# Local attention in a four-layer transformer: another order for ScalarE within a tile

## The chip, the cores and the metric

One core of a Trainium2 chip runs the whole network in one launch. The metric is device time in microseconds (us). The engines are TensorE (PE, with its weight loads PEld), VectorE (DVE), ScalarE (ACT), GpSimd (POOL) and SyncE (SP, which only issues DMAs here). Each takes its own instructions in the order in which they are written, and waits on semaphores for the others.

## The reference, cut to what matters

Four blocks (attention, feed-forward, each with residual and layer norm) work on 4 sequences of 1024 tokens with 128 features. The change lies in the last block's second half, a transformer of 6 layers; each has a local attention and a gated feed-forward:

```python
def attn_layer(x, Wqkv, qs, ksc, Wo):       # 16 heads of 64
    q, k, v = split(x @ Wqkv)               # x: half of its features taken from the token before
    q, k = l2norm(q) * qs, l2norm(k) * ksc
    q = q * cos * scale + rotate_half(q) * sin * scale
    k = k * cos * inv + rotate_half(k) * sin * inv
    out = local_attention(q, k, v)          # windows of 32; keys of the own and the previous window
    return out @ Wo
...
    sim = einsum('bhwie,bhwje->bhwij', bq, bk2) * QK_SCALE   # masked
    attn = softmax(sim, -1)
    out = einsum('bhwij,bhwje->bhwie', attn, bv2)
...
for i in range(6):
    x = attn_layer(shift_tokens(x), ...) + x
    x = ffn_layer(shift_tokens(x), ...) + x
```

## The kernel before, in words

`local_attention` (L2193) works on tiles of 128 tokens, 32 tiles a layer, as a software pipeline. In `body(t)` the engines finish tile t, prepare the keys and queries of tile t + 1 and project tile t + 2; tile t + 3 is shifted. The loop of 22 tiles in the middle is unrolled by two; the first two and the last six bodies are written out. Nothing plans the order but the order of the calls in each engine's `body`.

The steps of one tile, with the engine of each:

- *Shift*: TensorE transposes the loaded slot into PSUM bank `p_x[1]` (L2348), ScalarE copies it to `sT` (`shifted`, L2577).
- *Projections* 0 to 5 (TensorE, L2358): 0 and 1 give the halves of the keys, 2 and 3 those of the queries, 4 and 5 those of the values. They use two PSUM banks in turn, `p_w[0]` and `p_w[1]`; projection 1 of a tile waits for the copy of the values of the tile before (`s_vc`), projections 2 to 5 for VectorE's rotations 0 to 3 (`s_mul`).
- *Squares* 0 to 3 (ScalarE, `squares`, L2583) of projections 0 to 3, for the norms. VectorE's `rotate` n (L2473) waits for square n; it multiplies the projection with the tables, GpSimd adds the two products (`add`).
- *Norms*: VectorE sums the squares (`norms`), GpSimd takes the power -1/2, VectorE scales the keys (`scale_keys`, L2500), GpSimd the queries (`scale_queries`).
- *Turns*: TensorE transposes keys, queries, probabilities and mixed values (`turn`, L2360), four times 128 x 128 into `p_x[0]`, then four into `p_x[1]`. ScalarE copies each bank (`clean`, L2573). `fill` makes TensorE wait until the use before of that bank has been copied out; `USES` (L2234) is the order of the uses: bank 1 is used by shift, probabilities, keys, queries, mixed values, bank 0 by probabilities, keys, queries, mixed values and the output.
- *Scores* (TensorE, L2375), then VectorE's `centre` (L2508): the maxima and the differences, per head half. ScalarE's `exponentials` (L2597) wait for each difference (`s_sub`).
- *Mix* (TensorE, L2399) multiplies probabilities and values, `normalise` (VectorE), `turn_mixed`, `out_project` (TensorE, L2420), `result` (VectorE).

SP loads the slots, stores the results and copies the values into windows by 16 DMAs a tile (L2283, L2296).

TensorE's `body` runs: projections 0 and 1, shift, turn probabilities, turn keys, projection 2, turn queries, mix, projection 3, scores, turn mixed, projection 4, output, projection 5. ScalarE's runs: squares 0 and 1, shifted copy, two exponentials, copies of probabilities, keys and queries, squares 2 and 3, copies of the mixed values, two copies of values. In the last two bodies of a layer there is no tile t + 2 and so no square and no copy of values; the shifted copy ends one body earlier.

Of the kernel before, what the change touches and what calls it, by code (L numbers as in the profile page):

```python
# [2192 lines left out]
def local_attention(nc, g, layer):  # L2193
# [3 lines left out]
    with Phase(nc, "loc") as ph:  # L2197
# [42 lines left out]
        def use(b, name, tile):  # L2240

            if isinstance(tile, int) and tile < LEAD[name]:
                return BEFORE[b].index((name, tile))
            t = tile - LEAD[name]
            sofar = sum(len(uses(b, i)) for i in range(t)) if isinstance(t, int) else t * len(USES[b])
            return sofar + (len(BEFORE[b]) + uses(b, t).index(name))

        def first(t):
            return isinstance(t, int) and t == 0
# [5 lines left out]
        def loop(eng, prologue, body):  # L2255

            prologue()
            body(0, 0)
            body(1, 1)
            with eng.Fori(0, NT // 2 - 4) as it:  # L2260
                for u in range(2):
                    body(it * 2 + (2 + u), u)
            for t in range(NT - 6, NT):
                body(t, t & 1)

        def more(t, n):
            return not isinstance(t, int) or t + n < NT

        with nc.Block() as block:
# [301 lines left out]
            @block.scalar  # L2571
            def _(act):
                def clean(b, name, t, to):  # L2573
                    act.wait_ge(s_full[b], use(b, name, t) + 1)
                    act.activation(to, p_x[b][:].rearrange("p (a k) -> p a k", k=P), ACT.Copy).then_inc(s_clean[b], 1)  # L2575

                def shifted(t, s):  # L2577
                    if not isinstance(t, int) or t > 1:
                        act.wait_ge(s_w, (t - 1) * HALVES)
                    act.wait_ge(s_full[1], use(1, "SH", t) + 1)  # L2580
                    act.activation(sT[:, s, :], p_x[1][:, 0:P], ACT.Copy).then_inc(s_clean[1], 1)

                def squares(t, n):  # L2583
                    act.wait_ge(s_w, t * HALVES + (n + 1))
                    if not first(t):
                        act.wait_ge(s_red, t * 4 - 3 + n)
                    act.activation(square[:, ORDER[n]].rearrange("p h d -> p (h d)"), p_w[n % 2][:], ACT.Square)\  # L2587
                       .then_inc(s_sq, 1)

                def values(t, s, n):  # L2590
                    act.wait_ge(s_w, t * HALVES + (n + 1))
                    if not isinstance(t, int) or t > 1:
                        act.wait_ge(s_own[s], (t >> 1) * OWN)
                        act.wait_ge(s_cross[s], (t >> 1) * CROSS)
                    act.activation(v[:, s, n - 4, :], p_w[n % 2][:], ACT.Copy).then_inc(s_vc, 1)  # L2595

                def exponentials(t):  # L2597
                    if not first(t):
                        act.wait_ge(s_full[1], use(1, "PT", t - 1) + 1)
                        act.wait_ge(s_sum, t)  # L2600
                    for h in range(2):
                        act.wait_ge(s_sub, t * 2 + (h + 1))
                        act.activation(probs[:, :, h, :], diff[:, h], ACT.Exp).then_inc(s_exp, 1)  # L2603

                def keep_probs(t):
                    if not first(t):
                        act.wait_ge(s_pv, t)
                    for b in range(2):
                        clean(b, "PT", t, pT[:, 4 * b:4 * b + 4, :])

                def keep_keys(t, s):
                    if not first(t):
                        act.wait_ge(s_kp, t)
                    if not isinstance(t, int) or t > 1:
                        act.wait_ge(s_s, t - 1)
                    for b in range(2):
                        clean(b, "KT", t, kT[:, s, 4 * b:4 * b + 4, WINDOW:WINDOW + P])

                def keep_queries(t):
                    if not first(t):  # L2620
                        act.wait_ge(s_s, t)
                    for b in range(2):
                        clean(b, "QT", t, qT[:, 4 * b:4 * b + 4, :])

                def keep_mixed(t, b):
                    if b == 0 and not first(t):
                        act.wait_ge(s_full[0], use(0, "Y", t - 1) + 1)
                    clean(b, "OT", t, oT[:, 4 * b:4 * b + 4, :])

                def prologue():  # L2630
                    shifted(0, 0)
                    shifted(1, 1)
                    for n in range(4):
                        squares(0, n)
                    values(0, 0, 4)
                    values(0, 0, 5)
                    squares(1, 0)
                    squares(1, 1)
                    keep_keys(0, 0)
                    squares(1, 2)  # L2640
                    keep_queries(0)
                    squares(1, 3)
                    values(1, 1, 4)
                    shifted(2, 0)
                    values(1, 1, 5)

                def body(t, s):
                    if more(t, 2):
                        squares(t + 2, 0)
                        squares(t + 2, 1)  # L2650
                    if more(t, 3):
                        shifted(t + 3, 1 - s)
                    exponentials(t)
                    keep_probs(t)
                    if more(t, 1):
                        keep_keys(t + 1, 1 - s)
                        keep_queries(t + 1)
                    if more(t, 2):
                        squares(t + 2, 2)
                        squares(t + 2, 3)  # L2660
                    keep_mixed(t, 0)
                    keep_mixed(t, 1)
                    if more(t, 2):
                        values(t + 2, s, 4)
                        values(t + 2, s, 5)

                loop(act, prologue, body)

            @block.gpsimd
# [484 lines left out]
```

## Time and profile before

| | |
|---|---|
| time, median of 3 runs | 7527.09 us (7513.84 to 7544.21) |
| the profiled execution's own time | 7524.32 us |
| its span, first to last instruction | 7522.5 us |
| busy: TensorE, VectorE, ScalarE, GpSimd | 6083.1, 4899.4, 3517.6, 3068.4 us |
| exponentials (L2603) | 384 instructions, mean 630 ns |
| squares (L2587) | 768 instructions, mean 599 ns |

The local attention runs from about 3215 us to 7375 us of the span, in six stretches, with the gated feed-forward between them. The busy times are sums over the whole span, and matmuls are pipelined, so a busy TensorE need not be at its peak. What counts for a change in one stage is the chain of waits in that stage.

### The profile page before, as it was taken

To read this page: it belongs to the slowest core of one execution; us is meant where nothing else is said; L and a number is where in the kernel's file an instruction comes from. 1 tells how busy PE (TensorE), PEld (TensorE's weight loads), DVE (VectorE), ACT (ScalarE), POOL (GpSimd) and SP (SyncE) were. 2 spreads that over 40 slices of the span, in tenths; PEclk is the share of its full clock that TensorE was granted. 3 is DMA by queue.
4 is the path that set the end of the run, shared out by engine and by line. 5 is a ranking of instruction groups with operands and counts; after the bars stand their busy time and mean duration, and the time that the engine had idled before them with its cause. 6 is when DMAs were issued, how large, how long until landed. Compare 5 with 4: busy or idle time off the path is not lost. (4 is left out here: it accounts for less than half of the span.)

```text
span 7522.5 us, 223906 instructions
## 1 busy us (share of the span) xinstructions
PE 6083.1 (81%) x85514; PEld 4069.2 (54%) x85514; DVE 4899.4 (65%) x8518; ACT 3517.6 (47%) x5724; POOL 3068.4 (41%) x1935
## 2 busy tenths in 40 slices
PE   7999999645987786678868886887788778878885
PEld 4666666424765554445545554555456445545653
DVE  4888886354124544568747875786688668757774
ACT  4888886312334442245434543554354445534452
POOL 0000000000000001378737873785577468837772
PEclk8999998767998986889989998999999999999998
DMA  4000000000000000032222222222222222222222
GB/s 136 19 18 19 17 19 23 5 0 23 0 4 6 2 2 5 10 81 67 66 57 65 67 64 59 64 68 67 55 68 64 65 57 69 66 56 67 65 64 56
DMA packets 383168, 335.62 MB, mean 45 GB/s; under 512 B 175527, under 2 KB 270026, under 8 KB 381642
## 3 DMA queue, kind: packets, MB, share of 16 engines
q1 hardware_dynamic: 382794, 330.40, 17.5%
q8 instruction: 264, 4.33, 0.3%
q14 instruction: 110, 0.90, 0.0%
HBM read 79.26 MB, written 50.34 MB: 17 GB/s over the span
## 5 line engine op out<-in xcount | busy, mean ns | idle before, releaser
L2358 PE MATMUL loc_p_w<-layer_wqkv,loc_sT 128*128 128x512 f32 x2304 | 1212.5, 636 | 13.0 <-DVE loc_part L2485 12.5
L2682 POOL TENSOR_TENSOR loc_rnorm<-loc_floor,minus_half 128x16 f32<-128x16 f32 x384 | 1117.4, 2910 | 213.3 <-DVE loc_floor L2498 189.8
L2674 POOL TENSOR_TENSOR loc_rot<-loc_rot,loc_part 128x512 f32<-128x512 f32 x768 | 975.9, 1282 | 486.8 <-DVE loc_part L2485 486.6
L2483 DVE TENSOR_TENSOR loc_rot<-loc_p_w,layer_table 128x512 f32<-128x512 f32 x768 | 526.6, 686 | 669.2 <-ACT loc_square L2587 630.9
L496 DVE CUSTOM_DVE_ANT_0 att_biased<-att_p_s,time_bias 128x1024 f32<-128x1024 f32 x512 | 625.4, 1222 | 176.1 <-PE att_p_s L428 99.3
L546 ACT ACTIVATE att_probs<-att_biased,att_least 128x1024 f32<-128x1024 f32 x512 | 590.6, 1153 | 177.9 <-DVE att_least L496 168.7
L2587 ACT ACTIVATE loc_square<-loc_p_w 128x512 f32<-128x512 f32 x768 | 460.1, 599 | 448.7 <-PE loc_p_w L2358 448.7
L437 PE MATMUL att_p_t<-ident,att_probs 128*128 128x128 f32 x4096 | 564.7, 275 | 26.9 <-DVE att_pT L504 14.9
L437 PEld LDWEIGHTS att_p_t<-ident,att_probs 128*128 128x128 f32 x4096 | 468.8, 141 | 168.7 <-issue 59.3
L2358 PEld LDWEIGHTS loc_p_w<-layer_wqkv,loc_sT 128*128 128x128 f32 x2304 | 378.7, 198 | 277.8 <-ACT loc_v L2595 121.5
L2485 DVE TENSOR_TENSOR loc_part<-loc_p_w,layer_table 128x512 f32<-128x512 f32 x768 | 521.7, 679 | 0.0
L2364 PE MATMUL loc_p_x<-ident,loc_probs 128*128 128x128 f32 x1536 | 225.6, 293 | 355.9 <-ACT loc_probs L2603 353.0
L2689 POOL TENSOR_TENSOR loc_qn<-loc_rot,loc_rnorm 128x1024 f32<-128x1024 f32 x192 | 488.2, 2543 | 35.0 <-POOL loc_rnorm L2682 31.3
L2492 DVE TENSOR_REDUCE loc_power<-loc_square 128x8 f32<-128x512 f32 x768 | 476.9, 662 | 0.0
L583 POOL COPY att_v<-v_all 128x64 f32 (+1 forms) x64 | 15.1, 237 | 1124.9 <-PE att_p_o L449 1124.9
L2425 PEld LDWEIGHTS loc_p_x<-layer_wo,loc_oT 128*128 128x128 f32 x3072 | 367.1, 196 | 151.0 <-ACT loc_oT L2575 151.0
L2595 ACT ACTIVATE loc_v<-loc_p_w 128x512 f32<-128x512 f32 x384 | 229.5, 598 | 466.4 <-PE loc_p_w L2358 466.4
L2364 PEld LDWEIGHTS loc_p_x<-ident,loc_probs 128*128 128x128 f32 x1536 | 177.4, 148 | 463.4 <-issue 362.2
L2575 ACT ACTIVATE loc_oT<-loc_p_x 128x512 f32<-128x512 f32 x384 | 209.0, 595 | 464.9 <-PE loc_p_x L2364 464.9
L2425 PE MATMUL loc_p_x<-layer_wo,loc_oT 128*128 128x128 f32 x3072 | 402.9, 286 | 9.5 <-ACT loc_oT L2575 9.5
L504 DVE COPY att_pT<-att_p_t 128x512 f32<-128x512 f32 x512 | 351.0, 686 | 2.7 <-PE att_p_t L437 2.7
L2411 PE MATMUL loc_p_o<-loc_vw,loc_pT 64*32 64x64 f32 x24576 | 309.6, 226 | 44.4 <-issue 39.3
(412 smaller groups left out, 12199.3 us busy)
## 6 DMA issues: line engine op xcount, KB each, us to landing
loc_vw<-loc_v SPq DMA_DIRECT2D x3060, 64.0 KB, 2.0
loc_slot<-mirror SPq DMA_DIRECT2D x384, 32.0 KB, 1.7
mirror<-x_tok SPq DMA_DIRECT2D x192, 64.0 KB
gff_slot<-mirror SPq DMA_DIRECT2D x96, 128.0 KB, 2.5
mirror<-x_tok SPq DMA_DIRECT2D x48, 256.0 KB, 2.3
layer_wqkv<-in_L_ffn_Wqkv SPq DMA_DIRECT2D x7, 1536.0 KB, 8.0
q_terms<-prj_parts SPq DMA_DIRECT2D x24, 384.0 KB, 3.2
att_q<-q_terms SPq DMA_DIRECT2D x64, 144.0 KB
```

The lines of the kernel that those rows point to most:

```text
L437: mm = pe.transpose(p_t[n][:, j * P:(j + 1) * P], probs[:, t % 2, kt * P:(kt + 1) * P], g.ident[:])
L496: dve.tensor_tensor_reduce(biased[:, t % 2, :], p_s[t % 2][:], g.time_bias[:, TB - 1 - t:TB - 1 - t + SEQ], 1.0, -NEG, ALU.add, ALU.min, l ...
L546: act.activation(probs[:, t % 2, :], biased[:, t % 2, :], ACT.Exp, bias=least[:, t % 2:t % 2 + 1], scale=-1.0)\
L2358: pe.matmul(p_w[n % 2][:], sT[:, s, :], wqkv[:, m * CH:(m + 1) * CH], start=True, stop=True).then_inc(s_w, 1)
L2425: mm = pe.matmul(p_x[0][:, 0:D], oT[:, pair, :], wo[:, pair, :], start=(pair == 0), stop=(pair == PAIRS - 1))
L2483: dve.tensor_tensor(rot[:, m], x, cos.to_broadcast([P, HH, LOCAL_DH]), ALU.mult)
L2485: dve.tensor_tensor(part[:, m].rearrange("p h (a d) -> p h a d", a=2), swapped, sin.rearrange("p b (a d) -> p b a d", a=2).to_broadcast([P ...
L2492: dve.tensor_reduce(power[:, m * HH:(m + 1) * HH], square[:, m], AX.X, ALU.add).then_inc(s_red, 1)
L2587: act.activation(square[:, ORDER[n]].rearrange("p h d -> p (h d)"), p_w[n % 2][:], ACT.Square)\
L2674: pool.tensor_tensor(rot[:, m], rot[:, m], part[:, m], ALU.add).then_inc(s_add, 1)
L2682: pool.tensor_tensor(rnorm[:, half], floor_[:, half], g.minus_half[:, 0:LOCAL_HEADS], ALU.pow).then_inc(s_pow, 1)
L2689: pool.tensor_tensor(qn[:], rot[:, 0:2].rearrange("p a h d -> p (a h) d"), across(rnorm[:, 0:LOCAL_HEADS], LOCAL_DH), ALU.mult).then_inc(s ...
```

## The change

Only ScalarE's `body` changes. The exponentials of tile t come ahead of squares 0 and 1 of tile t + 2 and ahead of the shifted copy of tile t + 3, and square 2 of tile t + 2 stands between the copies of the keys and of the queries of tile t + 1.

```diff
                 def body(t, s):
+                    exponentials(t)
                     if more(t, 2):
                         squares(t + 2, 0)
                         squares(t + 2, 1)
                     if more(t, 3):
                         shifted(t + 3, 1 - s)
-                    exponentials(t)
                     keep_probs(t)
                     if more(t, 1):
                         keep_keys(t + 1, 1 - s)
+                    if more(t, 2):
+                        squares(t + 2, 2)
+                    if more(t, 1):
                         keep_queries(t + 1)
                     if more(t, 2):
-                        squares(t + 2, 2)
                         squares(t + 2, 3)
                     keep_mixed(t, 0)
                     keep_mixed(t, 1)
```

No instruction is added or removed, and no wait inside a step changes.

## Rows read from the trace of the kernel before

**Rows 1.** Busy us (instructions) of PE, PEld, DVE, ACT, POOL; PEclk, DMA share, GB/s
```profile
3322.00:3753.00 431.00, 375.19 (x7667) 253.60 (x7666) 345.16 (x582) 220.41 (x414) 347.12 (x195) 0.97 0.28 67
...
4745.00:5171.00 426.00, 370.34 (x7669) 249.08 (x7667) 343.86 (x579) 218.86 (x413) 347.31 (x194) 0.99 0.28 67
...
6887.00:7314.00 427.00, 375.48 (x7635) 254.99 (x7632) 336.11 (x567) 214.42 (x401) 340.46 (x190) 0.96 0.28 65
```
**Rows 2.** Waits: who for whom, us in total, times, longest
```profile
PE loc_p_x L2364 <- ACT loc_probs L2603: 353.0, 186, 1.9
```
**Rows 3.** Timeline of one tile: start, length, instruction, idle before and its releaser
```profile
4903.52 0.60 ACT L2595 ACTIVATE loc_v<-loc_p_w 128x512 f32<-128x512 f32 x1 [2.06 <-PE loc_p_w L2358]
...
4904.17 0.30 PEld L2358 LDWEIGHTS loc_p_w<-layer_wqkv,loc_sT 128*128 128x128 f32 x2 [0.66 <-ACT loc_v L2595]
...
4905.14 0.27 PE L2348 MATMUL loc_p_x<-ident,loc_slot 128*128 128x128 f32 x1
4905.42 0.60 ACT L2587 ACTIVATE loc_square<-loc_p_w 128x512 f32<-128x512 f32 x1 [0.35 <-PE loc_p_w L2358]
4905.45 0.69 DVE L2483 TENSOR_TENSOR loc_rot<-loc_p_w,layer_table 128x512 f32<-128x512 f32 x1 [0.54 <-ACT loc_square L2587]
4905.91 0.27 ACT L2581 ACTIVATE loc_sT<-loc_p_x 128x128 f32<-128x128 f32 x1
...
4906.07 1.15 ACT L2603 ACTIVATE loc_probs<-loc_diff 128x512 f32<-128x512 f32 x2
...
4907.35 1.09 PE L2364 MATMUL loc_p_x<-ident,loc_probs 128*128 128x128 f32 x8 [1.94 <-ACT loc_probs L2603]
...
4908.03 1.09 ACT L2575 ACTIVATE loc_pT<-loc_p_x 128x512 f32<-128x512 f32 x2 [0.82 <-PE loc_p_x L2364]
...
4908.68 1.15 PE L2364 MATMUL loc_p_x<-ident,loc_kn 128*128 128x128 f32 x8 [0.25 <-ACT loc_pT L2575]
...
4909.66 1.02 PE L2358 MATMUL loc_p_w<-layer_wqkv,loc_sT 128*128 128x512 f32 x2
...
4911.16 1.09 ACT L2575 ACTIVATE loc_qT<-loc_p_x 128x512 f32<-128x512 f32 x2 [0.70 <-PE loc_p_x L2364]
...
4912.13 0.60 ACT L2587 ACTIVATE loc_square<-loc_p_w 128x512 f32<-128x512 f32 x1
...
4913.03 0.69 DVE L2483 TENSOR_TENSOR loc_rot<-loc_p_w,layer_table 128x512 f32<-128x512 f32 x1 [2.23 <-ACT loc_square L2587]
...
4913.99 0.59 PE L2384 MATMUL loc_p_s<-layer_mask,layer_ident 128*128 x2
...
4920.77 0.60 ACT L2595 ACTIVATE loc_v<-loc_p_w 128x512 f32<-128x512 f32 x1 [2.07 <-PE loc_p_w L2358]
...
4921.42 0.30 PEld L2358 LDWEIGHTS loc_p_w<-layer_wqkv,loc_sT 128*128 128x128 f32 x2 [0.66 <-ACT loc_v L2595]
```
**Rows 4.** Timeline, ScalarE in a layer's last body but one
```profile
4501.35 0.60 ACT L2595 ACTIVATE loc_v<-loc_p_w 128x512 f32<-128x512 f32 x1 [2.27 <-PE loc_p_w L2358]
...
4501.85 1.14 ACT L2603 ACTIVATE loc_probs<-loc_diff 128x512 f32<-128x512 f32 x2
```
**Rows 5.** Timeline, VectorE's second difference of the tile of rows 3
```profile
4920.55 0.69 DVE L2517 TENSOR_TENSOR loc_diff<-loc_p_s,loc_top 128x512 f32<-128x512 f32 x1
```
**Rows 6.** Timeline, SP's queue in the same tile
```profile
4915.18 1.16 SPq L2302 DMA_DIRECT2D loc_vw<-loc_v  x2
4921.40 0.51 SPq L2292 DMA_DIRECT2D loc_vw<-loc_v  x1
```
**Rows 7.** Timeline of a longer tile: the transposes of its and the next tile's probabilities
```profile
4836.75 1.09 PE L2364 MATMUL loc_p_x<-ident,loc_probs 128*128 128x128 f32 x8 [1.93 <-ACT loc_probs L2603]
...
4855.59 1.09 PE L2364 MATMUL loc_p_x<-ident,loc_probs 128*128 128x128 f32 x8 [1.94 <-ACT loc_probs L2603]
```
**Rows 8.** Busy times and granted clock, as rows 1, of one us in that tile
```profile
4839.00:4840.00 1.00, 1.00 (x5) 0.83 (x4) 0.88 (x2) 0.74 (x2) 0.23 (x1) 0.50 0.52 121
```
**Rows 9.** One line's instructions: durations min/median/max in ns, first and last start
```profile
L2581 ACT ACT_TABLE_LOAD  x6: 1283/1283/1283, 3215.2 to 6770.3; - x6
```

## The prediction

> **What bounds the kernel now.** I read the granted clock and busy shares of the local attention first [rows 1]: in its steady stretches TensorE is busy 375.2 of 431 us (87%), VectorE 345.2 and GpSimd 347.1 (80% each), ScalarE 220.4 (51%). TensorE is the bound, and the question is which wait breaks its chain. The list of waits has one of size: the transposes of the probabilities wait for ScalarE's exponentials, 353.0 us in 186 times, 1.90 each, in every tile but a layer's last [rows 2].
>
> Then one clean tile in order of time [rows 3]; I write its times as us after 4900. ScalarE's last copy of values runs from 3.52 to 4.12 and lets the second projection's weights in at 4.17; the next tile's come in at 21.42, so the period is 17.25. ScalarE then idles, squares, idles, squares (5.42), copies the shifted slot (5.91) and only now starts the exponentials (6.07 to 7.22). TensorE had nothing to do after the slot's transpose (5.14, 0.27 long); it turns the probabilities at 7.35. From there TensorE hardly stops: the other waits in its matmuls are of 0.25. The exponentials' inputs had long been there: VectorE's second difference, for the tile after, ends at 20.55 + 0.69 = 21.24, and the exponentials that use it start at 6.07 + 17.25 = 23.32 [rows 3, 5]. So ScalarE's order, not data, makes the wait.
>
> **The change, step by step, in the same tile.**
> (a) Exponentials first. In a layer's last two tiles, which have no squares, they follow the copy of values at once, 0.50 after its start [rows 4]. So they start at 3.52 + 0.50 = 4.02 and end 1.15 later, 5.17, not 7.22.
> (b) Squares and slot behind them. ScalarE overlaps its neighbours by 0.11 (slot to 5.91 + 0.27 = 6.18, exponentials from 6.07), and a 0.60 square is followed after 0.49. First square 5.06, second 5.55 (its product was ready by 5.42), slot copy 6.04 to 6.31.
> (c) What is late next. The slot's transpose and half of the probabilities' transposes share PSUM bank 1. Bank 0's four can go at about 5.4, but bank 1's wait for the slot copy, which now stands behind the exponentials and both squares. From exponentials' end to transposes takes 0.13 (7.22 to 7.35), from transposes to their copy 0.68 (7.35 to 8.03). So bank 1 is turned at 6.43 and copied from 7.11 to 7.71. Before, the two copies ended at 8.03 + 1.09 = 9.12. Everything behind (keys, third projection at 9.66) depends on this copy: the tile gains 9.12 - 7.71 = 1.41 of the 1.9. Without the 0.11 overlaps it is 1.2; if also the bank-1 wait vanished, 1.94: the bounds.
> (d) Third square between the copies. The third projection moves to 9.66 - 1.41 = 8.25; its two matmuls (1.02) and ScalarE's lag behind a product (some 0.34) give the square at 9.6, ended 10.2. The copy of the queries, 11.16 before, could start at 9.75 and now waits until 9.6 + 0.49 = 10.1: 0.34 late. That is hidden: it ended at 12.25, and the scores, which wait for it, began at 13.99; now it ends at 11.2 and they begin at 12.6, with mixing and the fourth projection between. If that cover were gone, it would cost the 0.34. What it buys: the third rotation could start 0.3 after the square's end (12.13 + 0.60 to 13.03), at 10.5. But VectorE isn't there yet: its first rotation starts 0.39 after the first square, at 6.05 (5.45 before), and the work up to the third was 5.45 to 10.80 (13.03 less its idle 2.23), 5.35, so 11.4. With the old place of the square it would be 11.6. The move is worth 0.2 on VectorE and nothing at the end.
> (e) VectorE after that: from third rotation to last difference 13.03 to 21.24, 8.21 [rows 3, 5], now 11.4 to 19.6. ScalarE's next values end at 21.37 - 1.41 = 19.96, and the second exponential starts some 0.5 after the first, at 20.4: 0.8 of slack. The cover of the early exponentials is thin, but there. VectorE and GpSimd, 13.8 busy per tile, fill 87% of 15.84.
> (f) SP's queue keeps its order. Its two cross copies end at 15.18 + 1.16 = 16.34 and the next batch starts at 21.40 [rows 6]; of 5.06 idle, 3.65 stays. No DMA is added.
>
> Terms: 30 tiles of 32 in 6 layers have the new order with squares: 180 x 1.41 = 254.
>
> (g) Clock. In some tiles the granted clock falls to 0.50, the 1.2 GHz level, shortly after that wait: transposes at 4836.75 after idle 1.93, and the next tile's at 4855.59, 18.84 later and not 17.25 [rows 7], with a clock of 0.50 in 4839 to 4840 [rows 8]. Over the six steady stretches length x (1 - clock) is 12.9 + 12.5 + 4.3 + 17.1 + 8.5 + 17.1 = 72 [rows 1] (the first, the fastest and the last of the six stand there). The new waits are two short ones (about 0.4 before bank 1, 0.2 before the keys' second half), so fewer falls; nothing in the trace says how many. Between 0 and 72 I take half, 36.
>
> The Trainium skill ("TensorE: Matmul & The Clock Gate", section "HAM oscillation — how this bites in real kernels") says that gaps throttle the array again and that the loss is throttled time times the share of pulses withheld. The row's 1.6 per slow tile fits that; by the rule alone the whole 72 would return, a rival below.
>
> Sum on the profiled execution's own 7524.3 (span 7522.5 and 1.8 around): 7524.3 - 254 - 36 = 7234. It lies 2.8 under the median of the runs, 7527.1, which changes nothing.
>
> A page of the Trainium skill that speaks against the change is "ScalarE: Activation LUTs", section "Table sets: the hidden batching unit": calls should be batched by table set, and the new order goes from exponential straight to square. The trace has 6 table loads of 1283 ns, one a layer, although before too every tile goes square, copy, exponential, copy, square [rows 9]: these share a set, and the term is nothing.
>
> **Rivals.**
> 1. The clock comes back whole: 7524 - 254 - 72 = 7198. For it: the fall follows the wait. Against: some falls may have other causes.
> 2. Bank split worth nothing: both halves go only after the slot copy, at 6.43, the copies end at 6.43 + 0.68 + 1.09 = 8.20, gain 0.92, 166 in all: 7358. For it: the slot copy is the last release. Against: bank 0 has its own semaphore.
> 3. Another engine binds: VectorE or GpSimd, idle only 3.4 of 17.25, lose their slack to each other (the scaling of keys and of queries run at the same time), so that the period stays within 0.2 of 17.25: at most 36 off, about 7500.
> 4. A table load between exponential and square: 1.28 eats the 1.41, 180 x 0.13 = 23, so 7501. The single load per layer is against it [rows 9].
> 5. Slower: ScalarE takes its work in order, so a late difference now holds the squares, the slot copy and the values behind it too; the first rotation and the third projection follow. The place is the second exponential, where the difference has 0.8 in hand (e). It costs every us beyond; past 0.8 + 1.41 = 2.2 a tile the kernel is slower than before. If VectorE's loop grew by 2.5, 180 x 0.3 = 54: 7578. For it: the slack is thin. Against: VectorE's instructions are the same, and its idle was 2.23 and 0.54 in this tile.
>
> **How the numbers follow.** Forecast 7234: 0.60 (own range 7185 to 7290). Rival 1: 0.12. Rival 2: 0.14. Rival 3: 0.08. Rival 4: 0.01. Rival 5: 0.05. Faster or slower begins at 0.5%, 38 us, about what a measurement of this kernel can tell. Faster: 0.60 + 0.12 + 0.14 = 0.86; same: 0.09; slower: 0.05. The range reaches down past rival 1, towards 1.9 x 180 = 349 without the bank wait, which I cut at 7150, and up over rival 2: 7150 to 7370. Rivals 3 to 5 stay outside, 0.14.
>
> **What would show it.** Right: the transposes of the probabilities wait for the slot copy (ScalarE, line of the shifted copy) and no longer for the exponentials, in two groups of four; a period near 15.8; the third rotation's idle before it about gone; the wait for the second difference at the exponentials near zero; a clock of 0.99 and more in the steady stretches. Wrong: a long wait of the exponentials for the differences (rival 5), of the first rotation for the squares with the period unchanged (rival 3), or eight transposes in one piece after the slot copy (rival 2).

## The result, and the profile after

The changed kernel takes 7224.9 us (median of 4 runs, 7206.6 to 7226.7) against 7530.8 before on the same chip (four runs, the three of the table and one more): a ratio of 0.9598, 95% interval 0.9578 to 0.9617. The forecast was 7234. The profiled executions stand at 7524.3 before and 7226.0 after, 298 apart; the sums below are made on these.

Granted clock and busy shares of the steady stretches of the local attention, the first, the third and the last of six (columns as in [rows 1]):

```profile
3332.00:3719.00 387.00, 368.33 (x7657) 246.47 (x7657) 348.19 (x578) 211.65 (x410) 340.25 (x192) 1.00 0.31 73
...
4654.00:5041.00 387.00, 368.47 (x7657) 246.51 (x7658) 346.83 (x578) 211.97 (x411) 340.31 (x192) 1.00 0.31 73
...
6635.00:7022.00 387.00, 369.93 (x7656) 246.86 (x7656) 347.85 (x577) 211.12 (x407) 340.06 (x192) 1.00 0.31 73
```

The stretches are of the same tiles as in [rows 1]. TensorE is now busy for 95% of the time, 368 of 387 us, and the clock is 1.00 in all six, where it was 0.96 to 0.99.

The waits of TensorE's transposes for ScalarE (who for whom, total us, times, longest):

```profile
PE loc_p_x L2364 <- ACT loc_sT L2581: 73.4, 174, 0.5
...
PE loc_p_x L2364 <- ACT loc_probs L2603: 17.5, 12, 1.8
```

The wait of [rows 2], 353.0 in 186 times, is down to 17.5 in 12 times, two a layer: one in the first body, where ScalarE comes out of the prologue, and one in the last but one, where there are no squares and ScalarE's order is the old one. In its place stands the wait for the slot's copy, 0.42 each.

One tile after, in order of time (start, length, instruction, idle before and what ended it):

```profile
4667.26 0.60 ACT L2595 ACTIVATE loc_v<-loc_p_w 128x512 f32<-128x512 f32 x1 [2.07 <-PE loc_p_w L2358]
...
4667.76 1.14 ACT L2603 ACTIVATE loc_probs<-loc_diff 128x512 f32<-128x512 f32 x2
...
4668.80 1.07 ACT L2587 ACTIVATE loc_square<-loc_p_w 128x512 f32<-128x512 f32 x2
...
4669.02 0.65 PE L2364 MATMUL loc_p_x<-ident,loc_probs 128*128 128x128 f32 x4
4669.75 0.29 ACT L2581 ACTIVATE loc_sT<-loc_p_x 128x128 f32<-128x128 f32 x1
4669.77 0.69 DVE L2483 TENSOR_TENSOR loc_rot<-loc_p_w,layer_table 128x512 f32<-128x512 f32 x1 [0.83 <-ACT loc_square L2587]
...
4670.09 0.66 PE L2364 MATMUL loc_p_x<-ident,loc_probs 128*128 128x128 f32 x4 [0.41 <-ACT loc_sT L2581]
...
4670.78 0.60 ACT L2575 ACTIVATE loc_pT<-loc_p_x 128x512 f32<-128x512 f32 x1 [0.26 <-PE loc_p_x L2364]
...
4671.92 1.02 PE L2358 MATMUL loc_p_w<-layer_wqkv,loc_sT 128*128 128x512 f32 x2
...
4673.06 0.60 ACT L2587 ACTIVATE loc_square<-loc_p_w 128x512 f32<-128x512 f32 x1 [0.34 <-PE loc_p_w L2358]
...
4673.56 1.08 ACT L2575 ACTIVATE loc_qT<-loc_p_x 128x512 f32<-128x512 f32 x2
...
4673.75 1.80 PE L2411 MATMUL loc_p_o<-loc_vw,loc_pT 64*32 64x64 f32 x128
...
4675.31 0.69 DVE L2483 TENSOR_TENSOR loc_rot<-loc_p_w,layer_table 128x512 f32<-128x512 f32 x1 [0.19 <-issue]
...
4682.83 0.69 DVE L2517 TENSOR_TENSOR loc_diff<-loc_p_s,loc_top 128x512 f32<-128x512 f32 x1
...
4683.23 0.60 ACT L2595 ACTIVATE loc_v<-loc_p_w 128x512 f32<-128x512 f32 x1 [2.07 <-PE loc_p_w L2358]
...
4683.72 1.15 ACT L2603 ACTIVATE loc_probs<-loc_diff 128x512 f32<-128x512 f32 x2
```

From values to values it is 4683.23 - 4667.26 = 15.97 us; in [rows 3] it was 17.25. The probabilities are turned in two groups of four, the second one released by the slot's copy; the exponentials follow the values with no idle time; the third rotation no longer waits for its square. The trace has six table loads of 1283 ns, as before, so rival 4 had no part.

### The profile page after: what moved, and what is told of

Read it like the earlier page. It is cut to its first block and busy times, and to the rows that moved or that the text cites. A ratio compares the mean times of both kernels' runs of the same rounds, so it can differ in the third digit from the quotient of the medians.

```text
span 7224.2 us, 223906 instructions
## 1 busy us (share of the span) xinstructions
PE 6046.1 (84%) x85514; PEld 4018.9 (56%) x85514; DVE 4906.8 (68%) x8518; ACT 3472.9 (48%) x5724; POOL 3044.5 (42%) x1935
## 5 line engine op out<-in xcount | busy, mean ns | idle before, releaser
L2358 PE MATMUL loc_p_w<-layer_wqkv,loc_sT 128*128 128x512 f32 x2304 | 1175.1, 619 | 15.7 <-DVE loc_part L2485 15.0
L2587 ACT ACTIVATE loc_square<-loc_p_w 128x512 f32<-128x512 f32 x768 | 436.3, 593 | 494.0 <-PE loc_p_w L2358 493.2
L2411 PE MATMUL loc_p_o<-loc_vw,loc_pT 64*32 64x64 f32 x24576 | 339.8, 225 | 52.9 <-issue 47.9
L2411 PEld LDWEIGHTS loc_p_o<-loc_vw,loc_pT 64*32 64x32 f32 x24576 | 291.1, 105 | 103.1 <-issue 88.9
L428 PE MATMUL att_p_s<-att_k,att_q 72*128 (+1 forms) x1024 | 323.3, 397 | 15.3 <-DMA att_k<-k_terms 14.7
```

The source lines that it names most:

```text
L2358: pe.matmul(p_w[n % 2][:], sT[:, s, :], wqkv[:, m * CH:(m + 1) * CH], start=True, stop=True).then_inc(s_w, 1)
L2411: mm = pe.matmul(p_o[h][w * WINDOW:(w + 1) * WINDOW, pair * LOCAL_DH:(pair + 1) * LOCAL_DH], pT[rows, pair, w * WINDOW:(w + 1) * WINDOW], ...
```

## The experiments

### The two halves of the change, each alone

Exponentials first, the third square where it was:

```diff
                 def body(t, s):
+                    exponentials(t)
                     if more(t, 2):
                         squares(t + 2, 0)
...
-                    exponentials(t)
                     keep_probs(t)
```

> The kernel before with the exponentials at the head of ScalarE's body, and the third square left behind the copies of the queries. My theory (the early exponentials are the whole gain, the third square's place only gives VectorE 0.2 us of slack): within 20 us of the changed kernel's 7225, a period of 16.0 us, no fall of the clock in the steady tiles. Rival (the third square, 1.4 us earlier, carries a good part, because VectorE's rotation waited 2.2 us for it before): 7300 or more, a period of 16.4 or more, and a wait of the third rotation for its square.

Measured: 7212.1 us against 7514.3, ratio 0.9599 (0.9581 to 0.9617), the same as the whole change; a steady period of 15.92 to 16.00, against 15.92 to 15.99 in the changed kernel (from slot copy to slot copy).

The third square alone:

```diff
                         keep_keys(t + 1, 1 - s)
-                        keep_queries(t + 1)
                     if more(t, 2):
                         squares(t + 2, 2)
+                    if more(t, 1):
+                        keep_queries(t + 1)
+                    if more(t, 2):
                         squares(t + 2, 3)
```

> The kernel before with only the third square moved between the copies of keys and queries. My theory: nothing is gained, 7500 to 7540; the transposes still wait 1.9 us for the exponentials, the period stays 17.25, the clock still falls in a third of the tiles. Rival (third square carries a part): 7400 to 7480, a period of 16.6 to 17.0.

Measured: 7512.7 against 7514.3, ratio 0.9999 (0.9983 to 1.0015). In its list of waits the main one is as it was:

```profile
PE loc_p_x L2364 <- ACT loc_probs L2603: 353.1, 186, 1.9
```

So the exponentials' place is the whole gain, and the third square's place is worth nothing that these runs can tell (their intervals are 0.2% wide to either side), neither alone nor beside the other.

### What the wait cost through the clock

The kernel before, ScalarE's old order, with ten transposes that nobody reads in TensorE's wait:

```diff
+                    fill(0, "PT", t)
+                    for i in range(10):
+                        pe.transpose(p_x[0][:, (i % 4) * P:(i % 4 + 1) * P], g.ident[:], g.ident[:])
                     turn_probs(t)
```

> The kernel before, with ten transposes of the identity, whose result nobody reads, on TensorE in the wait for the exponentials (about 1.4 of its 1.94 us), before the transposes of the probabilities; ScalarE's order is the old one. My theory (TensorE's idle wait makes the clock fall, and the falls cost 72 us by length times 1 - clock): the period of an ordinary tile stays 17.25, but the tiles of 18.4 to 18.9 and the clock below 1.0 in the steady stretches go, 7440 to 7475. Rival (the falls have another cause, and the changed kernel lost them because everything moved): 7500 to 7530, tiles of 18.8 as often as before.

Measured: 7411.0 against 7523.5, ratio 0.9862 (0.9829 to 0.9895). The transposes of the probabilities, here and one tile on, and the first and third of the steady stretches (columns as in [rows 1]):

```profile
4826.05 1.25 PE L2452 MATMUL loc_p_x<-ident 128*128 128x128 f32 x10
4828.07 1.09 PE L2364 MATMUL loc_p_x<-ident,loc_probs 128*128 128x128 f32 x8 [0.77 <-ACT loc_probs L2606]
```

```profile
3320.00:3736.00 416.00, 389.78 (x7898) 271.98 (x7896) 342.53 (x579) 216.78 (x409) 344.27 (x193) 1.00 0.29 68
...
4706.00:5122.00 416.00, 390.20 (x7901) 272.39 (x7899) 342.94 (x580) 217.11 (x411) 344.74 (x193) 1.00 0.29 68
```

TensorE waits as long for its transposes as before, only 0.77 of it idle. The steady period is 17.14 to 17.29 in every tile, so nothing on the path became shorter; but the tiles of 18.4 to 18.9 are gone and the clock is 1.00. More work on the bounding engine made the kernel 1.4% faster. The rival cause is out: the idle wait makes the clock fall. It came out better than expected, 104 us (7524 x 0.0138, interval 79 to 129) and not 50 to 85. In part that is because the clock also fell in the first four tiles of each layer, which the sum of 72 left out. Before and here, the first layer's (columns as in [rows 1]):

```profile
3247.00:3324.00 77.00, 64.64 (x1276) 43.26 (x1276) 62.68 (x99) 36.84 (x71) 60.78 (x35) 0.96 0.27 64
```

```profile
3247.00:3320.00 73.00, 65.81 (x1319) 45.63 (x1316) 61.67 (x98) 36.16 (x69) 60.19 (x35) 1.00 0.28 66
```

Before, it is 0.96 in all six layers, 467 us together, which adds 467 x 0.04 = 19 to the 72: 91, inside the interval.

### The wait that is left

The changed kernel, with the slot's copy one square earlier:

```diff
                     if more(t, 2):
                         squares(t + 2, 0)
-                        squares(t + 2, 1)
                     if more(t, 3):
                         shifted(t + 3, 1 - s)
+                    if more(t, 2):
+                        squares(t + 2, 1)
                     keep_probs(t)
```

> The changed kernel with the shifted slot's copy between the first and the second square, so that PSUM bank 1 is free 0.49 us earlier. My theory (the rest of the wait before the second half of the probabilities' transposes sets the period now): that wait goes from 0.41 us to about zero, the period from 15.96 to about 15.55, 180 x 0.4 = 72 us less, about 7150. Rival (another engine, VectorE or GpSimd, has become the bound): 7210 to 7230, the period at 15.9, and a longer wait of TensorE elsewhere.

Measured: 7144.3 against 7514.3, ratio 0.9507 (0.9486 to 0.9527); the interval lies clear of the changed kernel's. Its slot copies, one tile apart, and the eight transposes of the second:

```profile
4696.41 0.28 ACT L2581 ACTIVATE loc_sT<-loc_p_x 128x128 f32<-128x128 f32 x1
...
4711.62 0.42 PEld L2364 LDWEIGHTS loc_p_x<-ident,loc_probs 128*128 128x128 f32 x4 [0.44 <-issue]
4711.63 1.22 PE L2364 MATMUL loc_p_x<-ident,loc_probs 128*128 128x128 f32 x8
4711.88 0.27 ACT L2581 ACTIVATE loc_sT<-loc_p_x 128x128 f32<-128x128 f32 x1
```

The matmuls are one piece again, with no wait shown ahead of the second four (the eight take 1.22; before they took 1.09). Steady periods are 15.43 to 15.53. So bank 1's wait for the slot's copy did set the period of the changed kernel; this order beats both.

### The longer mixing

In the tile shown above the mixing takes 1.80 us. In the clean tiles before it took 1.60 to 1.62, a few up to 1.64:

```profile
4911.49 1.61 PE L2411 MATMUL loc_p_o<-loc_vw,loc_pT 64*32 64x64 f32 x128
```

The changed kernel, with SP's copies of the values held until the next tile's mixing is over:

```diff
                     if not isinstance(t, int) or t > 1:
-                        sp.wait_ge(s_pv, t - 1)
+                        sp.wait_ge(s_pv, t)
                     for h in range(2):
```

> The changed kernel, with SP's 14 copies of the values held until the next tile's mixing has ended, so that they no longer run beside it. In the changed kernel the 128 small matmuls of the mixing take 1.78 us and not 1.61. Theory 1 (they contend with these copies, which write the tile that the mixing reads): 1.5 to 1.6 us, some 30 us less, about 7195. Theory 2 (TensorE's own supply of instructions, which had 1.9 us to run ahead in the wait): 1.78 stays, 7215 to 7235.

Measured: 7221.6 against 7514.3, ratio 0.9604 (0.9588 to 0.9621), no gain. In its trace (SPq is SP's queue):

```profile
4689.47 1.48 PE L2411 MATMUL loc_p_o<-loc_vw,loc_pT 64*32 64x64 f32 x128
4691.03 0.51 SPq L2292 DMA_DIRECT2D loc_vw<-loc_v  x1
4691.60 0.58 SPq L2294 DMA_DIRECT2D loc_vw<-loc_v  x1
4692.22 0.59 SPq L2292 DMA_DIRECT2D loc_vw<-loc_v  x1
...
4692.37 1.77 PE L2390 MATMUL loc_p_s<-loc_kT,loc_qT 64*32 64x64 f32 x128
```

and the changed kernel's own scores, which begin after SP has issued the last copy of the values, with the DMA engines' share in their first third (columns as in [rows 1]):

```profile
4692.96 1.49 PE L2390 MATMUL loc_p_s<-loc_kT,loc_qT 64*32 64x64 f32 x128
```

```profile
4692.96:4693.50 0.54, 0.54 (x56) 0.54 (x58) 0.54 (x2) 0.27 (x1) 0.54 (x1) 1.00 0.47 106
```

The first theory is right on the cause and wrong on the time. Without copies beside it, mixing takes 1.48 in every steady tile; the copies now run beside the scores, and these go from 1.49 to 1.77 (up to 1.79). The stretch moved with the copies. As the scores read no tile that the copies write, it isn't a matter of the tile. The changed kernel's scores take 1.49 although 0.47 of the DMA engines' time is still taken in their first third, so the end of the last copy does not stretch them. What the two share (TensorE's operands, its supply of instructions or something else) was not tried.

Both at once, on the fastest order: the copies held until the next scores are done, so as to run beside neither group.

```diff
-                    sp.wait_ge(s_vc, t * 2 + 2)
                     if not isinstance(t, int) or t > 1:
-                        sp.wait_ge(s_pv, t - 1)
+                        sp.wait_ge(s_s, t + 1)
+                    sp.wait_ge(s_vc, t * 2 + 2)
```

> The kernel with the shifted slot's copy between the first two squares (period 15.50), with SP's copies of the values also held until the next tile's scores are done, so that they run beside neither mixing nor scores. My theory (each of the two groups of 128 small matmuls takes 1.48 us without the copies, against 1.60 and 1.57 with them): period 15.3, 180 x 0.2 = 36 us less, about 7110. Rival (the copies then land too late for the mixing that reads them, or SP becomes the bound): a wait of the mixing for the copies, 7150 or more.

Measured: 7166.8 against 7523.5, ratio 0.9531 (0.9499 to 0.9563), not told apart from the 0.9507 without it: a miss by 57 us. The scores take 1.48 in every steady tile and the mixings 1.48 and 1.56 to 1.60 in turn, but the period is 15.43 instead of 15.49. In every second tile the weight loads for turning the mixed values now wait 0.24 for VectorE, which they don't in its base (total us, times, longest):

```profile
PEld loc_p_x L2364 <- DVE loc_o L2533: 27.3, 80, 1.7
```

In the base it is 9.9 in 6 times. That is small; most of the miss is in each layer's last tile, and it is the rival's wait of the mixing for the copies. Its copies start only after the layer's last scores, and the mixing comes sooner there, as no projections and no other scores stand ahead of it. The last copy (landed at 5053.39), the mixing, and the same mixing in the base:

```profile
5051.40 0.59 SPq L2292 DMA_DIRECT2D loc_vw<-loc_v  x1
...
5053.59 1.97 PE L2411 MATMUL loc_p_o<-loc_vw,loc_pT 64*32 64x64 f32 x120 [5.15 <-issue]
```

```profile
5045.66 1.41 PE L2411 MATMUL loc_p_o<-loc_vw,loc_pT 64*32 64x64 f32 x120 [0.84 <-ACT loc_pT L2575]
```

From the slot copy of a layer's 29th body to the first matmul of the next stage it is 79.3 us on the mean of the six layers and 73.8 in the base: 6 x 5.5 = 33 us lost, while the 28 tiles before gained 13 in all. The profiled executions are 16.6 apart (7162.65 and 7146.08).

## Why the prediction was right, and where it was not

The direction, the place and the total were right: 7226 in the profile against 7234. But two terms were off in opposite directions by nearly the same amount, the wait by 56 us and the clock by some 60. That the total missed by only 8 is luck.

**(a), (b), (c) Exponentials, squares, bank 1: right to 0.08 us.** Counted from the start of the values' copy, forecast and measured in the tile above: exponentials 0.50 and 0.50, first square 1.54 and 1.54, slot copy 2.52 and 2.49, second four transposes 2.91 and 2.83, their copy 3.59 and 3.52, third projection 4.73 and 4.66. "What is late next" was named: the slot's copy on bank 1, 0.41 of idle time. That it was on the path, e3 shows.

**(c) The size, 1.41 a tile: too high, 1.30.** The steady period fell from 17.25 to 15.95. The chain came 0.07 earlier than forecast, but from third projection to the next values it now takes 4683.23 - 4671.92 = 11.31 and not 20.77 - 9.66 = 11.11 [rows 3]. The step took all that stands behind the copy as moved and unchanged; the mixing was pushed into more of SP's copies, from 1.61 to 1.80 (e4). Step (f) looked at SP's queue only for its own idle time.

**180 equal tiles: too many.** Slot copies of the first and 29th body of the third layer, after, before, and with the wait filled:

```profile
4583.66 0.28 ACT L2581 ACTIVATE loc_sT<-loc_p_x 128x128 f32<-128x128 f32 x1
...
5040.55 0.29 ACT L2581 ACTIVATE loc_sT<-loc_p_x 128x128 f32<-128x128 f32 x1
```

```profile
4670.62 0.27 ACT L2581 ACTIVATE loc_sT<-loc_p_x 128x128 f32<-128x128 f32 x1
...
5170.70 0.27 ACT L2581 ACTIVATE loc_sT<-loc_p_x 128x128 f32<-128x128 f32 x1
```

```profile
4631.64 0.27 ACT L2584 ACTIVATE loc_sT<-loc_p_x 128x128 f32<-128x128 f32 x1
...
5121.58 0.27 ACT L2584 ACTIVATE loc_sT<-loc_p_x 128x128 f32<-128x128 f32 x1
```

Over 28 tiles that is 16.32, 17.86 and 17.50 each; the means over the six layers, taken the same way, are 16.33, 18.08 and 17.51. From before to filled is the clock, 0.57 x 168 = 96 us; from filled to after is the wait, 1.18 x 168 = 198; together 294 of the 298. (Outside these tiles the layers' ends are 28 shorter, the stages before and the layers' first tiles 24 longer.)

The period is steady from body 4 on, in 22 tiles a layer (the loop runs the 24 bodies 2 to 25, not 22 as the description of the kernel has it). In these 132 tiles the means are 17.73 before, 17.25 filled and 15.95 after: 63 us for the clock and 132 x 1.30 = 172 for the wait. The 36 others, the first and last of a layer, gave 33 for the clock and 26 for the wait, half of what a steady tile gives. In some of them TensorE's groups of small matmuls stop midway with nothing in the profile that they wait for, and in the filled kernel not in the same bodies as in the other two. Body 3 of the third layer, after and filled:

```profile
4642.36 0.34 PE L2411 MATMUL loc_p_o<-loc_vw,loc_pT 64*32 64x64 f32 x15 [1.53 <-issue]
```

```profile
4693.50 1.77 PE L2411 MATMUL loc_p_o<-loc_vw,loc_pT 64*32 64x64 f32 x128
```

Such stops sum to 36 us before, 33 filled and 39 after. With the clock, which still falls in a few of these tiles after (5 us more than filled), they make 11 of the 21 that are missing there to 1.30 a tile; the rest is open, and so are the stops' causes. So the wait's term was some 200 and not 254.

**(g) The clock: too low, some 100 and not 36.** Between 0 and 72 the text took half, because nothing in the trace said how many falls would stay. None stayed in the steady stretches, and the bound of 72 itself was low, as it covered only these. Rival 1's mechanism, to which the text gave 0.12, is what happened; its 7198 assumed the 254 beside it. The rule of the Trainium skill that was weighed there ("TensorE: Matmul & The Clock Gate", section "HAM oscillation — how this bites in real kernels") was the better guide: by it the whole loss returns. The filled wait agrees, with 96 in the 28 tiles, where length x (1 - clock) fell from 99 to 2, and 104 by the runs; in the 132 steady tiles alone it gave 63 of 73. The waits of that section's example are longer ones, for DMAs; that a wait of 1.94 can be enough is what these runs show.

**(d), (e) Third square and VectorE: right.** The queries' copy waits for the square, the scores hide it, and e2 finds no gain. The second difference ends at 4682.83 + 0.69 = 4683.52, the second exponential starts half a us after 4683.72: 0.7 in hand, 0.8 forecast. The slower rival needed more than 2.2 us there and had no part; rival 2's eight transposes in one piece after the slot's copy are not in the trace. Rival 3 is not this kernel's: e3 still gained by an earlier copy on ScalarE; the first short waits for VectorE are those of e6. The fill of 87% in (e) was a little low: the 431 us of [rows 1] hold some 24 tiles and not 25, so VectorE is busy 14.4 us a tile and not 13.8; after, it is busy 348 of 387 us, 90%, and GpSimd 88%.

## What to carry to other kernels

When an engine's program order holds back the one result that the bounding engine waits for, move that result to the head and leave what the others need less behind it; then look what the next release is, here a small copy that kept half a PSUM turn waiting, and move it too. A wait of TensorE costs its length and what it does to the clock: read the granted clock just behind it, count every stretch where it falls and not the steady ones alone, and if in doubt fill the wait with matmuls that nobody reads, which separates the two. When everything moves up, check what the moved groups now run beside. And when a transfer is held back, look at the last tile of the loop too: there it made e6 wait up to 5.2 us a layer, though not in the steady tiles.

## What the hardware showed that was not expected

- Ten useless transposes a tile in a wait of 1.9 us made the kernel 1.4% faster (ratio 0.9829 to 0.9895): the granted clock of the steady stretches went from 0.96 to 0.99 before to 1.00.
- A group of 128 small matmuls (64x64 by 32 columns, f32) takes 1.48 to 1.49 us alone; with SP's copies from on-chip memory to on-chip memory beside it, it takes 1.76 to 1.82 where it reads what they write (the changed kernel's mixing) and up to 1.79 where it does not (e4's scores).
